# The down product of a gated feed-forward layer by seven block products for a pair of chunks instead of eight

**Profile.** How to read it: one execution, slowest core, us unless ns; L and a number is a source line. 1 busy time by engine, 2 the same in 40 slices (tenths; PEclk the granted TensorE clock), 3 DMA queues, 4 the chain that set the end, 5 groups by cost and what they waited for, 6 DMA issues and landing times.

```text
span 1482.1 us, 19387 instructions; the slowest of 8 cores (1479.8 to 1482.1 us)
## 1 busy us (share of the span) xinstructions
PE 1454.5 (98%) x6810; PEld 668.6 (45%) x6948; DVE 667.1 (45%) x914; ACT 264.5 (18%) x341; POOL 217.0 (15%) x202
## 2 busy tenths in 40 slices
PE   6999999999999999999999999999999999999998
PEld 2444444444444444444444444444444444444443
DVE  2764446737443544454344435443544354353213
ACT  4422233324221012002200210121012002200210
POOL 3724435652110000000000000000000000000000
PEclk9999999999999999999999999999999999999999
DMA  9967868778996266328533753564266427524421
GB/s 297 305 208 227 251 210 284 219 201 225 283 283 182 64 196 177 118 60 228 183 105 89 214 166 86 149 188 140 65 208 179 114 81 207 164 85 113 145 70 57
DMA packets 140399, 252.95 MB, mean 171 GB/s; under 512 B 75664, under 2 KB 75664, under 8 KB 140304
## 3 DMA queue, kind: packets, MB, share of 16 engines
q1 hardware_dynamic: 135696, 243.31, 55.4%
q10 hardware_dynamic: 4608, 8.39, 1.5%
HBM read 197.13 MB, written 37.75 MB: 158 GB/s over the span
## 4 chain that ended last, share of the span: by engine, by line
PE 97%; DMA 1%; issue 1%; DVE 1%; SPq 0%; ACT 0%; DVEq 0%; POOLq 0%; ACTq 0%
PE ps L568 45%; PE ps L581 22%; PE ps L491 19%; PE ps L554 7%; PE ps L601 2%; PE ps L518 1%; PE ps L635 1%; DMA w_stage<-wk 1%; PE ps L592 1%; PE ps L541 0%; DVE texp L744 0%; SPq L290 0%; ACT texp L970 0%; SPq L296 0%; DVE q_stage L746 0%
## 5 line engine op out<-in xcount | busy, mean ns | idle before, releaser
L568 PE MATMUL ps<-ln1T,wgu 128*128 128x512 bf16 x3010 | 661.1, 379 | 3.3
L568 PEld LDWEIGHTS ps<-ln1T,wgu 128*128 128x128 bf16 x3072 | 300.6, 98 | 362.5
L581 PE MATMUL ps<-wd_sb,h_fm 128*128 128x512 bf16 x1459 | 323.2, 379 | 1.5
L870 DVE SCALAR_TENSOR_TENSOR h_fm<-ps,silu_b 128x512 bf16<-128x512 f32 x192 | 132.7, 691 | 398.8 <-ACT silu_b L1011 398.8
L1011 ACT ACTIVATE silu_b<-ps,consts 128x512 bf16<-128x512 f32 x192 | 131.9, 687 | 913.9 <-PE ps L568 913.9
L581 PEld LDWEIGHTS ps<-wd_sb,h_fm 128*128 128x128 bf16 x1488 | 145.6, 98 | 175.5
L1119 POOL TENSOR_TENSOR stats<-stats,consts 128x1 f32<-128x1 f32 x64 | 35.2, 549 | 1021.1 <-DVE stats L808 1012.4
L554 PE MATMUL ps<-a_mat,q_fm 128*128 128x512 bf16 x502 | 113.9, 379 | 0.6
L491 PE MATMUL ps<-wq_sb,xT 128*128 128x512 bf16 x499 | 112.3, 379 | 0.7
L833 DVE SCALAR_TENSOR_TENSOR outb<-ps,ln_bf 128x1024 f32<-128x1024 f32 x31 | 38.0, 1225 | 147.9 <-PE ps L581 147.9
L491 PE MATMUL ps<-wv_sb,xT 128*128 128x512 bf16 x436 | 99.3, 379 | 2.0 <-DVE k_tm L746 1.2
(11 more groups left out here) (62 smaller groups left out, 658.6 us busy)
## 6 DMA issues: line engine op xcount, KB each, us to landing
wgu<-scr_gu SPq DMA_DIRECT2D x192, 512.0 KB, 3.9
x_f<-x SPq DMA_DIRECT2D x32, 512.0 KB, 5.3
out<-outb SPq DMA_DIRECT2D x31, 512.0 KB, 3.0
wst<-wgi SPq DMA_DIRECT2D x24, 512.0 KB, 6.4
wst<-wui SPq DMA_DIRECT2D x24, 512.0 KB, 6.6
scr_gu<-wbf SPq DMA_DIRECT2D x48, 256.0 KB, 6.9
wst<-wdi SPq DMA_DIRECT2D x24, 512.0 KB, 7.0
xt_stage<-xt SPq DMA_DIRECT2D x18, 512.0 KB, 6.6
```

The lines of the kernel that those rows point to most:

```text
L568: mm = e.matmul(out[:, gi * 512:(gi + 1) * 512], wgu[:, m % 4, gi * D + j * 128:gi * D + (j + 1) * 128], ln1T[:, j, :], start=(j == 0), st ...
L581: mm = e.matmul(out[:, hl * 512:(hl + 1) * 512], h_fm[:, m, c * 128:(c + 1) * 128], wd[:, m, hl * 512:(hl + 1) * 512], start=(m == 0), sto ...
L870: e.scalar_tensor_tensor(h_fm[:, m, :], ps[p][:, 512:1024], INV127, silu_b[:, m % 2, :], ALU.mult, ALU.mult).then_inc(pair_free[p], 1)
```

**Old kernel.**

- time, median of 3 runs: 1482.77 us (1482.51 to 1483.94)
- the profiled execution: 1483.64 us, span 1482.1 us
- granted TensorE clock: 0.998 to 0.999 on all cores
- chain that ended last: 97% TensorE; L568 (gate/up) 45%, L581 (down) 22%
- busy share of the span: TensorE 98%, VectorE 45%, ScalarE 18%, GpSimd 15%
- first gate/up matmul, first down matmul: at 384.0 us, at 470.3 us

**Task.**

```python
q = elu(x @ Wq.T) + 1; k = elu(x @ Wk.T) + 1; v = x @ Wv.T     # 16 heads of 64
KV = einsum('bshd,bshe->bhde', k, v)
out = einsum('bshd,bhde->bshe', q, KV) / (einsum('bshd,bhd->bsh', q, k.sum(1)) + 1e-6)
x = layernorm(x + out @ Wo.T)
wg, wu, wd = (w_int / 127 for w_int in (w_gate, w_up, w_down))  # 3072x1024, 3072x1024, 1024x3072
h = silu(x @ wg.T) * (x @ wu.T)
y = layernorm(x + h @ wd.T)
```

**Patch.** Hidden blocks 2k and 2k+1 and the two chunks of a pair make a 2 x 2 block matrix of h, for each of 12 values of k; the down weights are cut in the same way, by hidden block and by the two halves of 512 output columns. Seven products of sums of blocks replace the eight products of blocks, each summed over k in PSUM. The four weight blocks of a step k become seven blocks in SBUF, of which five are sums or differences that GpSimd makes once. VectorE makes five sums or differences of h for each pair of steps, two of them in place. Each product lands in half a pair of banks and is added to one or two of the four quarters of the output, which takes 12 half-width additions per pair of chunks. The A matrix of the second sequence is stored to HBM and loaded over that of the first one later. The last pass of both layer norms moves from VectorE to ScalarE, for which GpSimd makes one more product per chunk.

```diff
+NK = NM // 2
+NB = 7
+PRODUCTS = ((3, 4), (2, 5), (1, 6), (7,))
...
+            o += [("O", t + 1, 0), ("D", t, 0), ("D", t, 1), ("D", t, 2), ("D", t, 3),
+                  ("O", t + 1, 1), ("O", t + 1, 2), ("D", t, 4), ("O", t + 1, 3),
+                  ("D", t, 5), ("D", t, 6), ("D", t, 7)]
         else:
-            o += [("D", t, c) for c in range(CPT)]
+            o += [("D", t, g) for g in range(8)]
...
-        wd = at("wd_sb", 64, [128, NM, D], BF16)
+        wd_a = at("wd_a", 48, [128, 16, 512], BF16)
+        wd_b = at("wd_b", 64, [128, 48, 512], BF16)
+        wd_c = at("wd_c", 194, [128, 6, 512], BF16)
+        wd_d = at("wd_d", 200, [128, 4, 512], BF16)
+        wd_e = at("wd_e", 208, [128, 10, 512], BF16)
...
+        h_sum = at("h_sum", 176, [128, 3, NK, 2, 128], BF16)
...
+        def wd_block(k, b):
+            u = NB * k + b
+            if u < 32:
+                return wd_b[:, u, :]
+            if u < 36:
+                return wd_d[:, u - 32, :]
+            if u < 46:
+                return wd_e[:, u - 36, :]
+            if u < 62:
+                return wd_a[:, u - 46, :]
+            if u < 78:
+                return wd_b[:, u - 30, :]
+            return wd_c[:, u - 78, :]
+        def h_block(i, c, k, pr):
+            tok = (2 * pr + c) * 128
+            return h_fm[:, 2 * k + i, tok:tok + 128]
+        def h_operand(i, k, pr):
+            if i in (3, 7):
+                return h_block((0, 1)[i == 7], 0, k, pr)
+            if i in (4, 6):
+                return h_block((1, 0)[i == 6], 1, k, pr)
+            return h_sum[:, {1: 0, 2: 1, 5: 2}[i], k, pr, :]
+        def wd_operand(i, k):
+            return wd_block(k, {1: 2, 2: 0, 3: 3, 4: 4, 5: 1, 6: 5, 7: 6}[i])
...
+            def store_a():
+                for i in (NJ - 2, NJ - 1):
+                    e.wait_ge(*freed("A", 1, i))
+                e.dma_start(scr_a[:], a_mat1[:].rearrange("p a b -> p (a b)")).then_inc(d_as, 16)
+            def load_a():
+                e.wait_ge(*done("O", TPS - 1, CPT - 1))
+                e.wait_ge(d_as, 16)
+                e.dma_start(a_mat0[:].rearrange("p a b -> p (a b)"), scr_a[:]).then_inc(d_al, 16)
...
-            def d_group(t, c):
-                out, sem = claim("D", t, c)
-                if t == 0 and c == 0:
-                    e.wait_ge(pool_w, JOB_WD + NM)
-                for m in range(NM):
-                    if c == 0 and m >= NM - 4:
-                        e.wait_ge(*freed("G", t, m))
-                    for hl in range(2):
+            def d_group(t, g):
+                pr, gg = divmod(g, 4)
+                out, sem = claim("D", t, g)
+                for hl, i in enumerate(PRODUCTS[gg]):
+                    for k in range(NK):
+                        if g == 0 and k >= NK - 2:
+                            e.wait_ge(*freed("G", t, 2 * k + hl))
+                        if g == 0 and t == 0 and hl == 0:
+                            e.wait_ge(pool_b, k + 1)
+                        if g == 1 and hl == 0 and k % 2 == 0:
+                            e.wait_ge(dve_hs, 6 * t + k // 2 + 1)
                         mm = e.matmul(out[:, hl * 512:(hl + 1) * 512],
-                                      h_fm[:, m, c * 128:(c + 1) * 128],
-                                      wd[:, m, hl * 512:(hl + 1) * 512],
-                                      start=(m == 0), stop=(m == NM - 1))
+                                      h_operand(i, k, pr), wd_operand(i, k),
+                                      start=(k == 0), stop=(k == NK - 1))
                 mm.then_inc(sem, 1)
-            def d_last():
-                out, sem = claim("D", NT - 1, CPT - 1)
-                for hl in range(2):
-                    for m in range(NM):
-                        mm = e.matmul(out[:, hl * 512:(hl + 1) * 512],
-                                      h_fm[:, m, (CPT - 1) * 128:CPT * 128],
-                                      wd[:, m, hl * 512:(hl + 1) * 512],
-                                      start=(m == 0), stop=(m == NM - 1))
-                    mm.then_inc((pe_half, sem)[hl], 1)
...
+                e.tensor_scalar_mul(st[:, 16:17], st[:, 12:13], -1.0)
                 e.tensor_scalar_add(st[:, 14:15], st[:, 13:14], EPS_LN).then_inc(dve_var, 1)
-                e.wait_ge(pool_rstd, n + 1)
-                e.tensor_scalar(out, src, st[:, 12:13], st[:, 15:16],
-                                ALU.subtract, ALU.mult).then_inc(dve_ln, 1)
...
+            def down_sum(t, g):
+                pr, gg = divmod(g, 4)
+                p, u = place["D", t, g]
+                first, second = ps[p][:, 0:512], ps[p][:, 512:1024]
+                lo, hi = slice(0, 512), slice(512, 1024)
+                def add(c, cols, product, sign=1.0, onto=None):
+                    y = outb[:, c, cols]
+                    return e.scalar_tensor_tensor(y, product, sign * INV127,
+                                                  y if onto is None else onto, ALU.mult, ALU.add)
+                if gg == 0:
+                    k = 2 * t + pr
+                    for c in range(2):
+                        if k:
+                            e.wait_ge(d_out[c], 16 * k)
+                    if k == 0:
+                        for i in range(CPT):
+                            e.wait_ge(d_qst[i], 16 * NT)
+                    z = [ln1_bf[:, ln_slot[t, 2 * pr + c], :] for c in range(2)]
+                    e.wait_ge(act_ln, ln_no["O", t, 2 * pr + 1] + 1)
+                    e.wait_ge(pair_done[p], u + 1)
+                    add(0, hi, first, onto=z[0][:, hi])
+                    add(1, hi, first, onto=z[1][:, hi])
+                    add(0, lo, second, onto=z[0][:, lo])
+                    add(1, lo, second, onto=z[1][:, lo]).then_inc(pair_free[p], 1)
                 else:
-                    for r in range(CPT):
-                        e.wait_ge(d_qst[r], 16 * NT)
-                e.wait_ge(pair_done[p], u + 1)
-                e.scalar_tensor_tensor(y, ps[p][:], INV127, ln1_bf[:, ln_slot[t, c], :],
-                                       ALU.mult, ALU.add).then_inc(pair_free[p], 1)
-                e.wait_ge(pair_free[p], u + 1)
-                layer_norm(ln_no["D", t, c], y, y)
-            def down_fin_last():
-                t, c = NT - 1, CPT - 1
-                n = ln_no["D", t, c]
-                p, u = place["D", t, c]
-                y = outb[:, c % 2, :]
-                st = stats[:, n % 4, :]
-                e.wait_ge(d_out[c % 2], 16 * (2 * t + c // 2))
-                for hl in range(2):
-                    hs = slice(hl * 512, (hl + 1) * 512)
-                    if hl == 0:
-                        e.wait_ge(pe_half, 1)
+                    e.wait_ge(pair_done[p], u + 1)
+                    e.wait_ge(*freed("D", t, g - 1))
+                    if gg == 1:
+                        add(1, lo, first)
+                        add(1, hi, first, -1.0)
+                        add(0, hi, second)
+                        add(0, lo, second, -1.0).then_inc(pair_free[p], 1)
+                    elif gg == 2:
+                        add(1, hi, first).then_inc(dve_y, 1)
+                        add(0, lo, first)
+                        e.wait_ge(dve_y, 2 * t + pr + 1)
+                        add(1, hi, second).then_inc(pair_free[p], 1)
                     else:
-                        e.wait_ge(pair_done[p], u + 1)
-                    e.scalar_tensor_tensor(y[:, hs], ps[p][:, hs], INV127,
-                                           ln1_bf[:, ln_slot[t, c], hs], ALU.mult, ALU.add
-                                           ).then_inc(dve_sum, 1)
-                    e.wait_ge(dve_sum, hl + 1)
-                    e.bn_stats(st[:, 6 * hl:6 * hl + 6], y[:, hs]).then_inc(dve_bn, 1)
-                e.wait_ge(dve_bn, 3 * n + 2)
-                e.bn_aggr(st[:, 12:14], st[:, 0:12]).then_inc(dve_bn, 1)
-                e.wait_ge(dve_bn, 3 * n + 3)
-                e.tensor_scalar_add(st[:, 14:15], st[:, 13:14], EPS_LN).then_inc(dve_var, 1)
-                e.wait_ge(pool_rstd, n + 1)
-                e.tensor_scalar(y[:, 0:512], y[:, 0:512], st[:, 12:13], st[:, 15:16],
-                                ALU.subtract, ALU.mult).then_inc(dve_half, 1)
-                e.tensor_scalar(y[:, 512:1024], y[:, 512:1024], st[:, 12:13], st[:, 15:16],
-                                ALU.subtract, ALU.mult).then_inc(dve_ln, 1)
+                        add(0, lo, first).then_inc(pair_free[p], 1)
...
+            def down_fin(t, pr, c):
+                e.wait_ge(*freed("D", t, 4 * pr + (2 if c else 3)))
+                n = ln_no["D", t, 2 * pr + c]
+                ln_stats(n, outb[:, c, :])
+                ln_mean(n)
...
+            def h_sums(t, n):
+                for m in range(4 * n, 4 * n + 4):
+                    e.wait_ge(*freed("G", t, m))
+                if t == 0:
+                    e.wait_ge(pool_b, NK)
+                ks = slice(2 * n, 2 * n + 2)
```

(191 more changed lines are left out.)

110 lines of the change are left out of this document (49 added, 61 removed), and 1 row of the table o.

**After the run.** The edit saved 1.2% of the run time.

The kernel now takes 1464.54 us (median of four runs, 1462.01 to 1466.08) against 1482.64 us before; the ratio is 0.9875, with a 95% interval of 0.9858 to 0.9892. It is faster by 18 us, where 37 us had been predicted, and lies above the range.

What follows compares the result with a forecast made beforehand. The prediction took TensorE to bound the kernel everywhere after the first microseconds: 41.4 us of down matmuls saved, against 5 us of first-tile waiting as likeliest and 0 to 1 us per tile for transposes, giving 1446 us, range 1440 to 1460.

Steps and rivals of the forecast that it cites:

- One down matmul in eight goes, 41.4 us: Down product: 84 instead of 96 matmuls per pair of chunks, 192 fewer at 0.216 us each, all on TensorE's path.
- VectorE keeps up in every tile: Each tile: VectorE's added sums and additions lie beside TensorE's path, some 90 us of work in about 133 us.
- The term for the sums of h: VectorE, each tile: 30 sums of h at about half of 1215 ns each, so 18 us.
- The half-width additions: VectorE, each tile: 24 additions out of PSUM at about 691 ns, 16.6 us where four took 4.9 us.
- The last transposes: Before each next tile: 13 us of down matmuls after them instead of 20.7; 0 to 1 us per tile allowed.
- GpSimd's weight sums take near 8 us a step: First tile: four half casts and five half-width additions per step, near 8 us, for twelve steps from 325.5 us.
- The feared case of additions twice as dear: GpSimd's bf16 additions at twice the estimate: 64 us more, TensorE waiting some 55, about 1497 us; chance of slower 0.04.
- The first tile costs 0 to 10 us, as a wait for the last weight sum: First tile: weight sums end at 430 to 445 us, TensorE can run to about 446; 5 us in all likeliest.
- Moving the last layer-norm pass to ScalarE: Final layer-norm pass: the prediction noted its move to ScalarE and gave no time for it.
- The store of the A matrix: First tile: the prediction did not name the store, only loads and buffers for GpSimd's weight sums to wait for.

**Why the gain was half of the one predicted.**

**The main cause.** The down product gave back 39.9 us on the slowest core (39.8 to 40.4 on the eight), close to the 41.4 us predicted. About 21 us were paid ahead of the first down product, 16 of them before the first gate/up matmul. That larger part is an order: four small operations on GpSimd, the inverse deviations of the first tile's layer norm, had been queued behind steps of weight sums; the int32 loads for those steps stood in the DMA queue behind transposes that waited for the same small operations; and ScalarE, whose program is in order too, waited for them ahead of evictions that TensorE needed. With nothing but the four of them moved forward in GpSimd's program the kernel took 1455.4 us instead of 1464.5, and the first gate/up matmul came at 386.4 us on average over the cores instead of 397.2 (382.6 before the change). With nothing but two loads moved ahead in the DMA queue it took 1453.8 us, with that matmul at 386.9 us. The rest of the late start was four loads of gate/up weights ahead of the last transpose: with the four operations early and these loads behind the transpose, the start was back at 382.6 us.

The other part lies in the first tile's gate/up stretch and is traffic. In the changed kernel that stretch took 4.8 us more on the slowest core, 2.4 us of them waits for gate/up weights. In the kernel with both edits the time was still 1457.2 us, because the stretch had grown to 93.6 us on average (82.9 before the change, 87.5 after it), with TensorE waiting for gate/up weights. With fifteen sixteenths of the 2 MB store of the second A matrix, and of its later load, left out as well, the stretch fell to 86.7 us and the time to 1448.1 us.

**One down matmul in eight goes, 41.4 us.** Right. From the first output product of the second tile to the end the kernel took 1015.1 to 1015.8 us before and 975.3 to 975.4 us after, on all eight cores, and a down matmul still takes 0.216 us. The missing 1.5 us are at the end: from the last matmul to the end it is 8.2 us (1454.9 to 1463.1) where it was 6.7 us (1475.4 to 1482.1). VectorE waited 5.7 us there for the stores of the pair before and then had a row of additions to catch up with.

**VectorE keeps up in every tile.** Right. The term for the sums of h was mis-sized on the safe side: 0.42 us a sum instead of half of 1215 ns, 12.5 us per tile instead of 18. The half-width additions took 0.68 us as forecast. The last transposes, with less down work behind them, cost nothing in the later tiles, where 0 to 1 us each had been allowed.

**GpSimd's weight sums take near 8 us a step.** Right, with some luck in the rounding: the halves of 1.04 and 2.13 us that it took for a cast and an addition add up to 7.4 us. Measured were four half casts of 0.6 us and five additions of 1.15 us, 8.0 us a step, and 9.0 us in four of the last five. The feared case of additions twice as dear did not come.

**The first tile costs 0 to 10 us, as a wait for the last weight sum.** This is the step that failed; the cost was 20.9 us on the slowest core, and elsewhere. The prediction laid the twelve steps of weight sums end to end from 325.5 us, put the end of the last one at 430 to 445 us, and looked at one reader only: VectorE, which needs the last sum for its sums of h. The last sum ended later still, at 463.2 us, since GpSimd stood for int32 loads for 33.0 us in all; VectorE did wait for it, 7.7 us, but TensorE went on through that wait on its other PSUM pairs without a hole. The price came earlier. The prediction did not ask what else stood in GpSimd's program between the steps, though the diff shows the four inverse deviations there. In the kernel before, GpSimd answered the second chunk's statistics 0.2 us after they were ready (342.3 to 342.5 us); in the changed kernel it took 19.4 us (342.0 to 361.4 us). The first gate/up matmul came at 400.1 us instead of 384.0 on the slowest cores. Of the 16.9 us more that TensorE took from 327 us to there, 12.7 us are holes in its timeline, waits for evictions of the A matrix (up to 6.2 us) and for the last transpose above all; nearly all the rest are matmuls that ran slower behind the holes. Sixteen query matmuls took 3.45 us ahead of the holes and 5.61 us (0.22 us of it a hole) behind the hole of 6.2 us. The granted clock was 0.50 from 365 to 368 us, right behind that hole, which is 1.2 of 2.4 GHz, and 0.90 in the window from 350 to 385 us, where it was 1.00 before. The Trainium skill (TensorE: Matmul & The Clock Gate, "Wait — 56ns, not 53.3ns?") gives 426.7 and 215.7 ns from start to start for 512 columns at 1.2 and 2.4 GHz; the sixteen matmuls, 0.34 us each, lie between, so a part of them ran at the lower level.

**Moving the last layer-norm pass to ScalarE was given no price.** It had none in the later tiles; in the first one it put evictions that TensorE needed behind the late inverse deviations. ScalarE's order alone was not the cause: with that pass moved behind the evictions the kernel took 1471.0 us, 6.5 us more, since the transposes then came later still and the first gate/up matmul waited 18.0 us for them. What the pass on VectorE would have cost in the first tile was not run.

**The store of the A matrix.** The prediction counted only with buffers that GpSimd waits for. The store is also 2 MB of traffic beside the late weight loads and the first loads of gate/up weights. Even before the change the DMA engines were busy 0.86 of the first gate/up stretch. With the four operations early and the gate/up loads behind the transposes they were full from 383 to 400 us (share 1.02 at 302 GB/s), at which rate 2 MB last an estimated 6.9 us; the stretch fell by as much on average when store and later load were cut. Of the 9.1 us that this cut gave, up to 2.6 us on the slowest core come from the later load, which had delayed a load of gate/up weights in the fourth tile. The Trainium skill (DMA: Bandwidth & Descriptors, "Where 436 GB/s comes from") puts a core's share of HBM at about 358 GB/s; the window above stayed below that, but slices of 4.5 us in the kernel before reached 386 GB/s, so no run here shows that share to be the limit.

**What stays open.** Whether the store costs by its bytes alone or also by GpSimd's wait for it was not separated: both went with the cut. The cut was made only with the four operations early and the gate/up loads behind the transposes; in the changed kernel itself it was not tried. Of the 7 us that the 1448.1 us still lie over the 1441 us that the saved matmuls alone would leave, 1.5 us are the end and most of the rest are waits for gate/up weights in the first tile, 4.7 us on the slowest core.

**What to carry to other kernels.**

When a change puts long work on an engine that was nearly idle, list the short operations that already sit in that engine's program and who waits for each: their delay is the length of what now stands ahead of them, not the sum of busy time. Follow each such wait through the DMA queue as well, since a load behind a transpose behind a small operation can close a ring that no engine's busy share shows. Then look at what the regained time runs into: here the earlier start was first lost again to late weights. And split the span at two or three marks on all cores before looking for a cause: here one table showed that the steady part gained all it should and where the rest was lost.

**What the runs showed that was not expected.**

A DMA transpose of normalised rows took 1.24 us to issue and 3.0 us to land in the quiet tiles, and 5.8 us for the last one of the first tile before the change. Issued within about 1 us of four slab loads of 512 KB its issue took 6.8 to 9.5 us and it landed after 11.8 to 14.9 us, in four kernels, with the DMA queue held meanwhile; where it came 5.4 us behind those loads, with two int32 loads moved ahead, it took 1.8 and 8.3 us. DMA engines that are busy all the time say little by themselves: between 383 and 400 us they were as full without the store (1.00) as with it (1.02), but only with it did TensorE wait for weights in that window. And a cure may be undone by its twin: the earlier inverse deviations and the two earlier loads, which each saved 9 to 11 us, saved only 5 us together.
